# One PSUM bank for each kind of preparation, projections inside the score order, and shift rows in halves

**Profile.** One profiled execution on the slowest core, in us unless ns is written; L12 is line 12 of the kernel. 1 busy time (PEld: TensorE's weight loads), 2 busy tenths in 40 slices (PEclk: granted clock), 3 DMA queues, 4 the chain that ended last, 5 costly groups with the idle time before them and its releaser, 6 DMA issues. The chain is left out here.

```text
span 634.2 us, 8203 instructions; the slowest of 8 cores (629.6 to 634.2 us)
## 1 busy us (share of the span) xinstructions
PE 529.3 (83%) x2842; PEld 272.0 (43%) x2842; DVE 396.7 (63%) x827; ACT 328.1 (52%) x572; POOL 296.2 (47%) x139
## 2 busy tenths in 40 slices
PE   2676977988798698878969878989997897999885
PEld 1443533443353353434434434435443555444553
DVE  3758478368557738827754873335148877888475
ACT  2554664556466466636637554643444313888521
POOL 3522648294855858557494766775633100000000
PEclk9956889799899989979989998999998999999999
DMA  7100200020020002002001000000000000000000
GB/s 211 50 35 34 90 0 2 34 87 0 2 109 1 2 33 67 0 2 83 0 2 67 1 2 1 1 2 0 1 0 2 0 1 1 1 2 2 1 0 17
DMA packets 8123, 14.91 MB, mean 24 GB/s; under 512 B 2049, under 2 KB 4481, under 8 KB 8082
## 3 DMA queue, kind: packets, MB, share of 16 engines
q1 hardware_dynamic: 8082, 14.40, 6.8%
HBM read 6.20 MB, written 0.26 MB: 10 GB/s over the span
## 5 line engine op out<-in xcount | busy, mean ns | idle before, releaser
L548 POOL TENSOR_TENSOR prob_sum<-prob_sum,probs 128x1024 f32<-128x1024 f32 x92 | 240.5, 2614 | 149.3 <-DVE prob_sum L754 114.7
L603 ACT ACTIVATE probs<-ps_s 128x512 f32<-128x512 f32 x256 | 143.4, 601 | 48.8 <-PE ps_s L895 43.0
L737 DVE CUSTOM_DVE_ANT_0 above<-ps_p,above 128x512 f32<-128x512 f32 x112 | 76.4, 684 | 125.4 <-ACT above L590 125.2
L905 PE MATMUL ps_o<-probs,v_tm 128*64 128x512 f32 x512 | 126.6, 616 | 0.0
L590 ACT ACTIVATE above<-ps_p 128x512 f32<-128x512 f32 x112 | 67.3, 604 | 74.8 <-PE ps_p L940 74.2
L895 PE MATMUL ps_s<-q_hi,k_hi 64*128 64x512 f32 x256 | 105.4, 448 | 0.6
L895 PE MATMUL ps_s<-q_lo,k_hi 64*128 64x512 f32 x256 | 101.7, 428 | 0.0
L895 PE MATMUL ps_s<-shift_rows,minus_one 64*128 64x512 f32 x256 | 99.1, 417 | 1.4 <-DMA shift_rows<-shift_fm 1.4
L895 PE MATMUL ps_s<-q_hi,k_lo 64*128 64x512 f32 x256 | 99.5, 418 | 0.0
L895 PEld LDWEIGHTS ps_s<-q_hi,k_hi 64*128 64x128 f32 x256 | 48.5, 199 | 47.0 <-issue 31.4
L940 PE MATMUL ps_p<-k_diff,q_hi 64*128 64x512 f32 x112 | 52.1, 479 | 12.9 <-DVE shift_fm L745 6.0
(11 more groups left out here) (272 smaller groups left out, 795.5 us busy)
## 6 DMA issues: line engine op xcount, KB each, us to landing
swapped<-rot SPq DMA_DIRECT2D x30, 256.0 KB, 2.4
x_tm<-in_x SPq DMA_DIRECT2D x2, 256.0 KB, 4.1
probs<-in_wq SPq DMA_DIRECT2D x1, 512.0 KB, 6.3
probs<-in_wk SPq DMA_DIRECT2D x1, 512.0 KB, 7.6
cos<-in_cos SPq DMA_DIRECT2D x1, 512.0 KB, 8.7
sin<-in_sin SPq DMA_DIRECT2D x1, 512.0 KB, 11.6
prob_sum<-in_wo SPq DMA_DIRECT2D x2, 256.0 KB, 11.2
qweights<-in_qweights SPq DMA_DIRECT2D x1, 384.0 KB
```

What stands on the lines that cost most here:

```text
L548: pool.tensor_tensor(prob_sum[c][:], prob_sum[c][:], probs[u % 4][:], ALU.add).then_inc(added, 1)
L603: act.activation(probs[u % 4][:, h], ps_s[:, score_bank(i)], ACT.Exp, scale=DH ** -0.5).then_inc(exp_done, 1)
L737: dve.tensor_tensor_reduce(to, bank, to, 1.0, LOWEST, ALU.add, ALU.max, shift_tm[m % 2][:, h * TT + k:h * TT + k + 1]).then_inc(emptied("h ...
L905: last = pe.matmul(ps_o[own[h], :], t.v_tm[:, k], probs[u % 4][:, h], start=(k == 0), stop=(k == TT - 1))
```

**Starting point.**

| what | us |
|---|---|
| time, median of 3 runs | 640.43 |
| lowest and highest run | 635.89, 640.48 |
| the profiled execution, time | 635.97 |
| the profiled execution, span of its slowest core | 634.2 |
| TensorE busy in that span | 529.3 |
| DVE busy | 396.7 |
| ACT busy | 328.1 |
| POOL busy | 296.2 |

**Computes.**

```python
c_q = h @ w_down_q.T
c_kv = h @ w_down_kv.T
q = (c_q @ w_up_q.T).reshape(b, s, H, DH).transpose(0, 2, 1, 3)
k = (c_kv @ w_up_k.T).reshape(b, s, H, DH).transpose(0, 2, 1, 3)
v = (c_kv @ w_up_v.T).reshape(b, s, H, DH).transpose(0, 2, 1, 3)
q = _apply_rope_subspace(q, DR)
k = _apply_rope_subspace(k, DR)
scale = 1.0 / np.sqrt(DH).astype(np.float32)
scores = jnp.einsum('bhqd,bhkd->bhqk', q, k) * scale
attn = jax.nn.softmax(scores, axis=-1)
out = jnp.einsum('bhqk,bhkd->bhqd', attn, v)
out = out.transpose(0, 2, 1, 3).reshape(b, s, H * DH)
out = out @ w_out.T + residual
```

**Modification.** Bank 0 now holds projections, sums, output projections and turned shifts; bank 1 holds only the products with the difference; bank 2 only those with the second half. A projection does one chunk after the other in bank 0, and its products stand between the scores of the block. The 16 scores, the maxima and the projection are in a new order. The four score banks are two for each head, with a semaphore for each. Each block has at most one tile of maxima; five tiles of the first pair are done ahead of the loop, not eight. Shifts are turned and placed in two halves. The difference of the keys is taken from the unrounded keys. The orders of ACT, DVE, POOL and of the queue of SyncE follow. The diff, cut to its core:

```diff
-PAIR_PROJECT_AT = {1: 0, 2: 1}
-FIRST_PROJECT_AT = {2: 0, 4: 1}
-FIRST_TAKE_AT = {3: 0, 5: 1}
-TAKE_AT, HI_AT = (2, 4), (8, 11)
-SUMS_AT, OUT_AT, TURN_AT = (1, 5), (3, 7), 6
-LAST_SUMS_AT, LAST_OUT_AT = (1, 4), (3, 6)
-SCALE_AT, LAST_SCALE_AT = (5, 13), (5, 10)
...
+FIRST_PAIR_PROJECT_AT, PAIR_PROJECT_AT = {2: 0, 4: 1}, {1: 0, 4: 1}
+FIRST_PROJECT_AT = {1: 0, 3: 1}
+FIRST_TAKE_AT = {2: 0, 4: 1}
+FIRST_TILES = 5
+HI_AT = {2: 1, 5: 0}
+SUMS_AT, OUT_AT = (1, 5), (4, 7)
+SCALE_AT, LAST_SCALE_AT = (4, 12), (4, 11)
+TURN_AT = {2: (0, 1), 6: (1, 0)}
+def tile_in(n, b):
+    m, k = (n, FIRST_TILES + b) if b < 3 else (n + 1, b - 3)
+    return (m, k) if m < PAIRS else None
...
+def projects_in(n, b):
+    return (FIRST_PAIR_PROJECT_AT if n == 0 else PAIR_PROJECT_AT).get(b) if n + 2 < PAIRS else None
+def turn_in(n, b):
+    if b not in TURN_AT or n + TURN_AT[b][0] >= PAIRS:
+        return None
+    return n + TURN_AT[b][0], TURN_AT[b][1]
...
+    order = [(("project", m, o, c), (4 * m + 2 * o + c) % BANKS) for m in range(2) for o in range(2) for c in range(NQC)]
+    order += [(("turn", 0, 0), 2)]
+    for n in range(PAIRS):
         for b in range(BLOCKS):
-            if b in PAIR_PROJECT_AT and n + 2 < PAIRS:
-                order += [("project", n + 2, PAIR_PROJECT_AT[b], c) for c in range(NQC)]
-            first, middle, last = maxima_in(n, b)
-            for tiles in (first, middle, last):
-                order += [(part, *x) for part in ("diff", "half") for x in tiles]
-            order += chunk_done_in(n, b)
-            if b == TURN_AT:
-                order += [("turn", n + 1)]
-    spare = [x for b in range(BLOCKS) for x in chunk_done_in(LAST, b)] + [("sum", LAST_CHUNK), ("out", LAST_CHUNK)]
-    return ({use: (i % BANKS, i // BANKS) for i, use in enumerate(order)} |
-            {use: (BANKS, i) for i, use in enumerate(spare)})
+            if projects_in(n, b) is not None:
+                order += [(("project", n + 2, projects_in(n, b), c), 0) for c in (1, 0)]
+            if tile_in(n, b):
+                order += [((part, *tile_in(n, b), h), bank) for h in (1, 0) for part, bank in (("diff", 1), ("half", 2))]
+            order += [(x, 0) for x in chunk_done_in(n, b)]
+            if turn_in(n, b):
+                order += [(("turn", *turn_in(n, b)), 0)]
+    order += [(("sum", LAST_CHUNK), BANKS), (("out", LAST_CHUNK), BANKS)]
...
-        def prepare(n, u):
-            for o in range(2):
-                if n == 0 and u == o:
-                    hi(1, o)
-                if n + 2 < PAIRS and u == TAKE_AT[o]:
-                    take(n + 2, o)
-                if n + 2 < PAIRS and u == HI_AT[o]:
-                    hi(n + 2, o)
+        def prepare(n, b):
+            if b == 1 and n > 0:
+                copy_o(2 * n - 1)
+            if b == 5:
+                copy_o(2 * n)
+            if n == 0 and b == 1:
+                hi(1, 0)
+            if b == 2 and n + 1 < PAIRS:
+                hi(n + 1, 1)
+            if b == 5 and n + 2 < PAIRS:
+                hi(n + 2, 0)
...
-                first, middle, last = maxima_in(n, b)
-                prepare(n, u)
-                for x in first:
-                    keep_above(*x)
-                wait_probs_free(n, u)
-                for h in range(2):
-                    exponentials(n, u, h)
-                for x in middle:
-                    keep_above(*x)
-                prepare(n, u + 1)
-                wait_probs_free(n, u + 1)
-                exponentials(n, u + 1, 0)
-                for x in last:
-                    keep_above(*x)
+                tile, o = tile_in(n, b), projects_in(n, b)
+                prepare(n, b)
+                if tile:
+                    keep_above(*tile, 1)
+                exponentials(n, u, 0)
+                if o is not None:
+                    take(n + 2, o, 1)
+                    exponentials(n, u + 1, 0)
+                    exponentials(n, u, 1)
+                else:
+                    exponentials(n, u, 1)
+                    exponentials(n, u + 1, 0)
+                if tile:
+                    keep_above(*tile, 0)
                 exponentials(n, u + 1, 1)
-                if b == 0 and n > 0:
-                    copy_o(2 * n - 1)
-                if b == BLOCKS // 2:
-                    copy_o(2 * n)
+                if o is not None:
+                    take(n + 2, o, 0)
...
-    def score_bank(i):
-        first_last = 2 * UNITS * LAST
-        return i % SCORE_BANKS if i < first_last else (i - first_last) % (SCORE_BANKS - 1)
+    def score_bank(u, h):
+        return ps_s[:, 2 * h + u % 2]
...
         def difference(m):
-            dve.wait_ge(hi_done, 2 * (m + 1))
+            dve.wait_ge(rot_done, 2 * (m + 1))
             if m >= 2:
-                wait_filled(dve, "half", m - 2, TT - 1, 0) if m > 2 else dve.wait_ge(half_full, 2 * TT)
-            k = k_hi[m % AHEAD]
-            dve.tensor_tensor(k_diff[m % 2][:], k[:, 0:QC].bitcast(F32), k[:, QC:].bitcast(F32), ALU.subtract).then_inc(k_diff_done, 1)
+                wait_filled(dve, "half", m - 2, TT - 1, 0)
+            k = rot[1]
+            dve.tensor_tensor(k_diff[m % 2][:], k[:, 0:QC], k[:, QC:], ALU.subtract).then_inc(k_diff_done, 1)
...
-        def shift(m):
-            bank = wait_filled(dve, "turn", m)
-            if m > 0:
-                dve.wait_ge(shift_in, 32 * m)
-            dve.tensor_copy(shift_fm[:], bank[0:2 * TT, 0:P]).then_inc(emptied("turn", m), 1)
+                                     shift_tm[m % 2][:, 2 * k + h:2 * k + h + 1]).then_inc(emptied("half", m, k, h), 1)
+        def shift(m, c):
+            bank = wait_filled(dve, "turn", m, c)
+            if m + c > 0:
+                dve.wait_ge(shift_in, 32 * (2 * m + c))
+            dve.tensor_copy(shift_fm[:], bank[0:TT, 0:P]).then_inc(emptied("turn", m, c), 1)
...
             if b == 2 and n > 0:
                 normalise(2 * n - 1)
-            if b == 6 and n < LAST:
+            if b == 6:
                 normalise(2 * n)
         def between(n, b):
@@ -778,73 +791,77 @@
             m = n + 2
             if b == 0 and n > 0:
                 add_y(2 * n - 2)
-            if b == 0 and n == LAST:
-                t.first_lane.dequantise(dve)
-            if b == 0 and n == 0:
-                difference(1)
+            if b == 1 and n == 0:
+                lo(1, 0)
             if b == 1:
                 add_pair(2 * n)
+            if b == 2 and 0 < n < PAIRS - 2:
+                rope_sin(m, 0)
+            if b == 3:
+                shift(n, 1)
+            if b == 3 and n == 0:
+                rope_sin(m, 0)
+            if b == 3 and n < LAST:
+                lo(n + 1, 1)
+            if b == 4 and m < PAIRS:
+                rope_add(m, 0)
+            if b == 4 and n == LAST:
+                t.first_lane.dequantise(dve)
+            if b == 5:
+                add_y(2 * n - 1) if n > 0 else None
+                add_pair(2 * n + 1)
+            if b == 6 and m < PAIRS:
+                rope_sin(m, 1)
+            if b == 7 and n < LAST:
+                shift(n + 1, 0)
+            if b == 7 and m < PAIRS:
+                lo(m, 0)
+        def behind(n, b):
+            m = n + 2
+            if b == 0 and n == 0:
+                rope_sin(1, 0)
+                rope_add(1, 0)
+            if b == 0 and 0 < n < LAST:
+                rope_add(n + 1, 1)
+                difference(n + 1)
+            if b == 1 and n == 0:
+                rope_sin(1, 1)
+                rope_add(1, 1)
+                difference(1)
             if b == 3 and m < PAIRS:
                 rope_cos(m, 0)
-            if b == 4 and n > 0:
-                add_y(2 * n - 1)
-            if b == 4 and m < PAIRS:
-                rope_sin(m, 1)
-            if b == 5 and m < PAIRS:
-                rope_add(m, 1)
-            if b == 5 and n == LAST:
-                normalise(2 * n)
-            if b == 6 and m < PAIRS:
-                difference(m)
-            if b == 7 and n < LAST:
-                shift(n + 1)
             if b == 7 and m < PAIRS:
-                lo(m, 1)
-            if b == 7 and n == LAST:
-                add_y(2 * n)
-        def behind(n, b):
-            m = n + 2
-            if b == 0 and n == 0:
-                for o in range(2):
-                    lo(1, o)
-            if b == 2 and m < PAIRS:
-                rope_sin(m, 0)
-            if b == 3 and m < PAIRS:
-                rope_add(m, 0)
-            if b == 4 and m < PAIRS:
                 rope_cos(m, 1)
-            if b == 5:
-                add_pair(2 * n + 1)
-            if b == 6 and m < PAIRS:
-                lo(m, 0)
             if b == 6 and n == LAST:
                 add_late(LAST_SUMMED + 2)
             if b == 7 and n == LAST:
                 for k in range(LAST_SUMMED + 3, TT):
                     add_late(k)
-        for o in range(2):
-            rope_sin(0, o)
-            rope_add(0, o)
+        rope_sin(0, 0)
```

(160 more changed lines are left out.)

149 lines of the change are left out of this document (68 added, 81 removed).

**Estimate beforehand.** Waits between engines, not one engine's work, were taken to set each head pair's time. Gains of 28, 8 and 3 us (39 us) less 18 us of new waits gave net 21 us: 640 - 21 = 619 us, between 602 and 641.

**After the run.** Run time went down by 9.6%.

The kernel after took 573.1 us in its profiled execution, against 635.97 us before. The ratio is 0.9036, with a 95% interval of 0.8914 to 0.9158: 8 to 11% faster. The median of all four executions was 584.81 us.

The account below looks back on a forecast made before the run.

Parts of the forecast that it names:

- matmul work is the same: In the attention loop, TensorE's matmul work was taken as unchanged, with no gain or loss counted for it.
- The start: Three tiles moved from ahead of the loop into it were to bring perhaps 3 us.
- The wait for the scaled chunk: TensorE's output projection waits 13 times for POOL's scaled chunk; about 28 of 31.3 us were to go.
- The banks: Banks by kind were to remove half, 8 us, of TensorE's 16.3 us of waits for banks with unrelated readers.
- The 18 us of new waits: In the loop, busier DVE, ACT and POOL were to cost 18 us in waits for exponentials, maxima and pair sums.

**Why the prediction was wrong.**

The forecast was 619 us, between 602 and 641, and the profiled execution took 573.1 us. The direction and the largest single gain were right; the sum was 21 us and the gain three times that. The loop below is the time from the first to the last score product: 418.7 us before, 365.7 us after.

In the forecast's own terms, TensorE's waits were to shrink by 18 us (28 and 8 us gone, 18 us new). The rows of its waits shrank by 32 us, from 50.9 us (95 to 460 us of the kernel before) to 19.1 us (95 to 400 us after). Its busy time was to stay, as "matmul work is the same"; in windows over the whole loop it fell by 21.8 us (370.5 to 348.7 us). The start was to give 3 us and gave 12.1 us. Point by point:

- **The wait for the scaled chunk (forecast: about 28 of 31.3 us go): right in mechanism, near in size.** Output projections waited 13 times, for 31.3 us, for POOL's scaling; in the kernel after that wait has no row. With this place put back alone the loop took 22.0 us more (387.7 against 365.7 us), and with it moved alone in the kernel before 22.9 us less (395.8 against 418.7 us).
- **The banks (forecast: 8 us gained): wrong, the sign too.** With the three banks in turn again and all else kept, the changed kernel took 573.3 us, and its loop was 6.7 us shorter (359.0 against 365.7 us). The waits for unrelated readers did go with a bank for each kind, but TensorE then waits 16.9 us for the maxima that empty the single bank of second halves, 2.0 us of it at one place in each pair. Nor did putting the projections between the scores bring anything: with them back at the start of their block the time was 572.0 us.
- **The start (forecast: 3 us): mis-sized.** The first score starts 12.1 us earlier. Five of those were not in my sum at all: they lie in the first rotation. DVE in the kernel before, then POOL there, then DVE after (start us, us):

```profile
26.04 3.27 DVE L686 TENSOR_TENSOR rot<-probs,swapped 128x1024 f32<-128x1024 f32 x1
...
30.48 3.40 DVE L686 TENSOR_TENSOR rot<-probs,swapped 128x1024 f32<-128x1024 f32 x1
34.99 0.69 DVE L701 TENSOR_TENSOR k_diff<-k_hi 128x512 fp32r<-128x512 f32 x1 [1.11 <-ACT k_hi L567]
```

```profile
22.55 5.67 POOL L523 TENSOR_TENSOR probs<-rot,cos 128x1024 f32<-128x1024 f32 x2 [5.29 <-ACT rot L560]
30.46 2.34 POOL L526 TENSOR_TENSOR q_lo<-rot,q_hi 128x1024 fp32r<-128x1024 f32 x1 [2.24 <-ACT q_hi L567]
```

```profile
24.90 1.23 DVE L699 TENSOR_TENSOR rot<-probs,swapped 128x1024 f32<-128x1024 f32 x1
...
28.50 1.23 DVE L699 TENSOR_TENSOR rot<-rot,swapped 128x1024 f32<-128x1024 f32 x1
29.76 0.69 DVE L714 TENSOR_TENSOR k_diff<-rot 128x512 fp32r<-128x512 f32 x1
```

  POOL's two multiplications ran from 22.55 to 28.22 us, and DVE's first addition, begun at 26.04, took 3.27 us and ended 1.1 us after them; the same addition takes 1.23 us after. The second took 3.40 us before, beside a subtraction of POOL that ended at 32.80 us, again 1.1 us ahead of it, and 1.23 us after. The change gives one of the two multiplications to DVE and starts POOL's subtractions behind both additions. The key difference ends at 30.5 us and not at 35.7, also because it no longer waits 1.11 us for ACT's rounding, and the rotation starts 1.1 us earlier. The Trainium skill, SBUF — State Buffer, "SBUF: two separate sides", says that VectorE and GpSimd share one port pair: where a VectorE instruction has two SBUF inputs and a GpSimd instruction reads SBUF, the one that starts first holds the pair to its end and the other blocks. The ends of both additions, 1.1 us after POOL's, agree with that. The three tiles moved into the loop account for about 6 us of the earlier start, and 4.4 us of it is paid back in the loop: with all eight tiles ahead the loop started at 46.8 us and took 361.3 us.
- **ACT's wait for the rotation (not in the forecast): the step that failed.** I had taken only those waits as gains in which TensorE itself stood, and put the change of ACT's order at nothing. In the waits of the kernel before from 95 to 460 us, ACT's own two rows for its rounding were the sign (us in total, times, longest us):

```profile
ACT q_hi L567 <- DVE rot L686: 15.7, 5, 3.2
...
ACT k_hi L567 <- DVE rot L686: 6.9, 5, 1.4
```

  These 22.6 us of ACT, which has 30 us of work in a pair of 54, looked like harmless idle time. But ACT works in program order, and the relu and exponentials that TensorE needs stood behind the rounding. As long as the output projection's wait stood in front, this cost TensorE little: it waited 3.6 us for the relu from 80 to 400 us. With the output projection's place moved alone in the kernel before, that wait rose to 13.3 us; with the two roundings moved later as well it fell to 0.5 us, and the loop from 395.8 to 381.9 us. The change does the rounding of the queries at the start of block 5 and that of the keys in block 2 of the next pair, when the rotation has long been done. With the old, bunched schedule of the preparation put back the changed kernel took 593.7 us; with only the two roundings moved later in that kernel it took 576.6 us, and its loop fell from 382.3 to 364.9 us. The Trainium skill, PSUM — Partial Sum Buffer, "Engine vs sequencer instructions", calls ScalarE's queue strict FIFO; the trace of the run with the bunched preparation agrees: a relu that was next in line started 3.1 us after the end of the product that it reads, behind a rounding that had waited 3.18 us.
- **The 18 us of new waits (forecast): right in kind, wrong as a sum.** A new wait for maxima did come, 16.9 us. But the forecast left 11 us of the old waits beside it, and in the kernel after these are gone: the only other row is 2.2 us for the turned shifts. New waits for the relu came only while ACT's roundings stood early (13.3 us, the bullet above), and the change moves them.
- **TensorE's busy time and the granted clock (forecast: no change).** In the kernel before, each of the eight falls of the granted clock from 80 us to the loop's end came behind a stand of TensorE of 2.9 to 3.3 us. Around one wait for the scaled chunk, the product behind the wait, then weight loads:

```profile
221.28 1.10 PE L926 MATMUL ps_p<-o_norm,g_all 128*128 128x512 f32 x2 [3.32 <-POOL o_norm L537]
```

```profile
222.30 0.18 PEld L895 LDWEIGHTS ps_s<-q_hi,k_hi 64*128 64x128 f32 x1 [0.76 <-issue]
...
222.98 0.33 PEld L895 LDWEIGHTS ps_s<-q_hi,k_lo 64*128 64x128 f32 x1
...
225.54 0.33 PEld L895 LDWEIGHTS ps_s<-shift_rows,minus_one 64*128 64x128 f32 x1
...
228.25 0.19 PEld L873 LDWEIGHTS ps_p<-c_hi,w_hi 64*128 64x128 f32 x2 [0.81 <-issue]
```

  TensorE stood for 3.32 us, until 221.28 us; the loads of 128 columns at 222.30 us took 0.18 us, from 222.98 us on 0.33 us, for the next 3 us, and at 228.25 us 0.19 us again. The two levels are 2.4 and 1.2 GHz. Two of the eight windows of the loop before, and their sum:

```profile
112.30:165.60 53.30, 46.78 (x252) 22.75 (x251) 35.98 (x56) 31.68 (x58) 31.50 (x13) 0.92 0.10 36
...
218.80:273.30 54.50, 44.57 (x249) 21.91 (x249) 34.59 (x52) 30.62 (x56) 36.88 (x16) 0.97 0.08 29
...
sum 433.80, PE 370.49 PEld 181.34 DVE 257.02 ACT 233.94 POOL 265.63; mean PE 46.31 PEld 22.67 DVE 32.13 ACT 29.24 POOL 33.20
```

  Over all eight windows of the loop the granted clock was 0.94 in the mean before (0.84 to 0.97) and 0.97 after (0.91 to 1.00). An estimate from that: a share of twice what is lacking to 1 was at 1.2 GHz, some 54 of 434 us before and 24 of 382 us after, so about 15 us of the gain is matmuls that ran at full clock. TensorE's busy time in those windows fell by more, from 370.5 to 348.7 us; the other 7 us or so are about what the busy time of the last pair lost (from 42.4 to 34.6 us, below). I read it as part of the waits' price and not as a cause beside them: the runs that moved only a wait changed the mean clock too (from 0.939 over the span to 0.948 with the output projection moved in the kernel before, and from 0.952 to 0.966 with the roundings moved in the bunched one). No run separates the two. The Trainium skill, TensorE: Matmul & The Clock Gate, "What's actually happening", says that the throttled clock is the default state and that activity releases it; the rows above agree, with the full clock back after 3 us of products at the low one.

**The main cause of the measured outcome:** two instructions that stood in an engine's order ahead of the work that they wait for, and that the change puts later. The loop became 53.0 us shorter. Of that 22 to 23 us came from the output projection, which waited for POOL's scaling, and 14 to 17 us from ACT's roundings, which waited for DVE's rotation with the relus and exponentials for TensorE behind them. On the median of the eight cores these are 20 and 23 us, and 14 and 16 us. In the kernel before, these two changes of place alone took the loop from 418.7 to 381.9 us and the time from about 638 to 601.7 us. The start gave 12.1 us, and 4.4 us of it came back in the loop. Left open are the 16 us between that loop of 381.9 us and the 365.7 us of the changed kernel, 23 us if its banks are used in turn (359.0 us). It is neither the place of the projection's products (359.6 us with them at the start of their block) nor the spread of the preparation (364.9 us with it bunched and the roundings late). In the old orders the output add held up TensorE for 14.3 us through a bank in turn, and some may lie there.

About 7 us of it lie in the last pair. From its first score product to the end of the loop it takes 42.9 us before, 42.0 us with the two moves alone, and 34.8 us after. Before, then after:

```profile
428.60:471.50 42.90, 42.39 (x204) 21.34 (x203) 13.55 (x16) 17.79 (x32) 24.81 (x12) 0.97 0.00 0
```

```profile
371.60:406.40 34.80, 34.62 (x214) 17.76 (x215) 16.32 (x28) 18.80 (x36) 26.69 (x12) 1.00 0.00 1
```

TensorE is recorded as busy for nearly all of both (42.39 and 34.62 us), so no row of waits shows this gain. The old last pair used three score banks in turn and the new one uses all four, two for each head, in a new order of the scores; no run isolates that.

**What to carry to other kernels.**

Read the waits of every engine that works in program order, not only those of the busiest one: an idle engine with slack costs nothing only if what stands behind its wait is not needed by the bottleneck. Put an instruction that waits for another engine's long chain a block later, as soon as nothing needs it earlier; here two such moves took 37 us out of the loop without any change in the work. Which buffer an instruction uses mattered less than where it stands in the order: a bank for each kind of use cost some 6 us of loop where the one bank was emptied late.

**What the runs showed of the hardware.**

A stand of TensorE of 3.32 us was followed by 3 us in which the weight loads took 0.33 us instead of 0.18 us, so that this wait cost more than its own length. Two kernels whose waits differ have loops with a mean clock of 0.95 and 1.00 (from 80 to 400 us, with the bunched preparation and early or late roundings). And an addition of 128x1024 on DVE took 1.23 us by itself and 3.27 us when it began 2.2 us before the end of a multiplication on POOL.
